# Pool's rotation chain reordered, the scaling moved behind it, and SP's queue order changed in a fused attention and expert kernel

### What does this kernel compute?

```python
# x: 4 x 1024 x 128, 16 heads of 64
q, k, v = x @ Wq.T + bq, x @ Wk.T + bk, x @ Wv.T + bv      # then split into heads
q = q * cos + rotate_half(q) * sin                          # the rotation
k = k * cos + rotate_half(k) * sin
attn = softmax(q @ k.T / 8)                                 # per head, 1024 x 1024
out = attn @ v
x = layernorm(x + out @ Wo.T + bo)
x = layernorm(x + shared_ffn(x) + routed_ffn(x))            # 8 experts, the best 2 of each token
```

### Which lines change?

`o_sum` and `recip` get a second pair of buffers, so that the outputs of two pairs are kept. In Pool's queue an even step runs sine q, bias k, cosine k, sum q, sine k, sum k; both scalings of a pair move to the end of the odd step, behind bias and cosine of the next q. In SP's queue `turn_over` moves from between `turn_maxima` and `maxima` to behind the swap. ScalarE's copy into `o_sum` waits for the scaling of four heads before instead of two.

```diff
-        o_sum = sb("o_sum", [P, 2, KT, DH + 1], F32)
-        recip = sb("recip", [P, 2, KT], F32)
+        o_sum = sb("o_sum", [P, 2, 2, KT, DH + 1], F32)
+        recip = sb("recip", [P, 2, 2, KT], F32)
...
                 if g + 1 < NB * NH:
                     turn_maxima(g + 1)
-                if g % 2 == 0 and n > 1:
-                    turn_over(n - 2)
-                if g + 1 < NB * NH:
                     sp.wait_ge(max_turned, g * 16 + 16)
                     maxima((g + 1) // 2 % 2, (g + 1) % 2)
...
                 if g % 2 and n + 3 < NB * PAIRS:
                     swap_biased(n + 3, 0)
+                if g % 2 == 0 and n > 1:
+                    turn_over(n - 2)
...
-                dve.tensor_copy(o_sum[:, hp, 4:8, :], o_view).then_inc(out_copied, 1)
+                dve.tensor_copy(o_sum[:, g // 2 % 2, hp, 4:8, :], o_view).then_inc(out_copied, 1)
...
-                dve.reciprocal(recip[:, hp, :], o_sum[:, hp, :, DH]).then_inc(rec_done, 1)
+                dve.reciprocal(recip[:, g // 2 % 2, hp, :], o_sum[:, g // 2 % 2, hp, :, DH]).then_inc(rec_done, 1)
...
-                if g > 1 and half == 0:
-                    act.wait_ge(scaled, g - 1)
-                act.activation(o_sum[:, g % 2, 4 * half:4 * half + 4, :], o_view, ACT.Copy).then_inc(out_copied, 1)
+                if g > 3 and half == 0:
+                    act.wait_ge(scaled, g - 3)
+                act.activation(o_sum[:, g // 2 % 2, g % 2, 4 * half:4 * half + 4, :], o_view, ACT.Copy).then_inc(out_copied, 1)
...
-                pool.tensor_tensor(to, o_sum[:, hp, :, 0:DH], recip[:, hp, :].unsqueeze(2).to_broadcast([P, KT, DH]),
+                pool.tensor_tensor(to, o_sum[:, g // 2 % 2, hp, :, 0:DH],
+                                   recip[:, g // 2 % 2, hp, :].unsqueeze(2).to_broadcast([P, KT, DH]),
                                    ALU.mult).then_inc(scaled, 1)
...
                 if g % 2 == 0:
                     rotate_sin(n, 0)
-                    if g > 1:
-                        scale(g - 2, 0)
-                    rotate_add(n, 0)
                     bias(n, 1)
                     rotate_cos(n, 1)
-                    if g > 1:
-                        scale(g - 1, 1)
+                    rotate_add(n, 0)
                     rotate_sin(n, 1)
                     rotate_add(n, 1)
-                elif n + 1 < NB * PAIRS:
-                    bias(n + 1, 0)
-                    rotate_cos(n + 1, 0)
+                else:
+                    if n + 1 < NB * PAIRS:
+                        bias(n + 1, 0)
+                        rotate_cos(n + 1, 0)
+                    if g > 1:
+                        scale(g - 3, 0)
+                        scale(g - 2, 1)
```

### What did one profiled run look like?

The page is one execution under the profiler, slowest core; times in us unless marked ns, Lnnn a source line. Parts: engine busy times, 40 slices in busy tenths (PEclk is TensorE's granted clock), DMA queues, the critical chain, the costliest instruction groups (busy, mean ns, idle before and its releaser), DMA issues.

```text
span 870.9 us, 20816 instructions
## 1 busy us (share of the span) xinstructions
PE 843.2 (97%) x8062; PEld 528.0 (61%) x8062; DVE 786.7 (90%) x1131; ACT 693.9 (80%) x1430; POOL 630.6 (72%) x399
## 2 busy tenths in 40 slices
PE   5979999999999999999999999999998999999997
PEld 1345555555555555555555555555565888888886
DVE  8969999999999999999999999999987767778876
ACT  3579999999999999999999999999997333333230
POOL 4578988888798888888889898887751555434454
PEclk7789999999999999999999999999999999999999
DMA  5153333333333333333333243333312323332233
GB/s 146 46 148 92 78 71 71 67 66 78 84 74 76 65 76 69 65 69 82 82 68 77 65 77 67 66 77 78 66 37 54 98 98 111 110 101 64 71 109 122
DMA packets 80100, 70.07 MB, mean 80 GB/s; under 512 B 53570, under 2 KB 58050, under 8 KB 79874
## 3 DMA queue, kind: packets, MB, share of 16 engines
q1 hardware_dynamic: 80002, 68.74, 32.4%
HBM read 22.99 MB, written 2.23 MB: 29 GB/s over the span
## 4 chain that ended last, share of the span: by engine, by line
POOL 44%; PE 26%; issue 18%; DVE 6%; DMA 3%; ACT 1%; SPq 1%; POOLq 0%; DVEq 0%; ACTq 0%
POOL qk_rope L1229 13%; POOL qk_cos L1218 13%; POOL qk_swap L1222 7%; POOL qk_raw L1211 7%; PE ring L764 5%; PE pE L764 5%; PE pO L798 4%; PE pE L798 4%; POOL stage L1205 3%; PE pE L602 2%; DVE nmax L877 2%; PE ring L472 2%; PE ring L573 1%; PE pO L500 1%; DMA nmax_t<-nmax 1%
## 5 line engine op out<-in xcount | busy, mean ns | idle before, releaser
L877 DVE TENSOR_REDUCE nmax<-ring 128x1 bf16<-128x1024 f32 x512 | 599.9, 1219 | 20.8 <-PE ring L472 13.4
L1159 ACT ACTIVATE prob<-pE 128x512 bf16<-128x512 f32 x1024 | 558.3, 710 | 11.3 <-PE pE L602 10.2
L602 PE MATMUL pE<-qk_aug 128*128 128x512 bf16 x1024 | 355.0, 382 | 7.4 <-ACT qk_raw L1111 3.4
L472 PE MATMUL ring<-qk_aug 128*128 128x512 bf16 x1024 | 312.1, 387 | 5.1 <-DVE qk_aug L868 2.4
L500 PEld LDWEIGHTS pO<-vt,prob 128*128 128x128 bf16 x4096 | 209.0, 98 | 121.4 <-ACT o_sum L1120 11.9
L500 PE MATMUL pO<-vt,prob 128*128 128x65 bf16 x4096 | 245.1, 194 | 0.4 <-ACT o_sum L1120 0.4
L1222 POOL TENSOR_TENSOR qk_swap<-qk_swap,sin 128x1024 bf16<-128x1024 bf16 x62 | 131.6, 2123 | 70.0 <-DMA qk_swap<-qk_raw 69.8
L602 PEld LDWEIGHTS pE<-qk_aug 128*128 128x128 bf16 x1024 | 99.2, 97 | 101.6 <-ACT prob L1159 44.4
L1218 POOL TENSOR_TENSOR qk_cos<-qk_raw,cos 128x1024 bf16<-128x1024 bf16 x62 | 131.7, 2124 | 9.0
L1229 POOL TENSOR_TENSOR qk_rope<-qk_cos,qk_swap 128x1024 bf16<-128x1024 bf16 x62 | 131.6, 2124 | 7.2 <-POOL qk_swap L1222 5.3
L472 PEld LDWEIGHTS ring<-qk_aug 128*128 128x128 bf16 x1024 | 87.1, 98 | 55.0 <-DVE nmax L877 14.0
(11 more groups left out here) (171 smaller groups left out, 792.9 us busy)
## 6 DMA issues: line engine op xcount, KB each, us to landing
arena<-gates SPq DMA_DIRECT2D x64, 256.0 KB, 5.3
qk_aug<-qk_rope SPq DMA_DIRECT2D x126, 128.0 KB, 2.3
qk_swap<-qk_raw SPq DMA_DIRECT2D x124, 128.0 KB, 2.3
out_dram<-sum SPq DMA_DIRECT2D x7, 256.0 KB, 2.3
raw_w<-in_w_upT SPq DMA_DIRECT2D x4, 384.0 KB, 3.4
qk_aug<-nmax_t SPq DMA_DIRECT2D x64, 2.0 KB
xtok<-in_xtok SPq DMA_DIRECT2D x1, 1024.0 KB
nmax_t<-nmax SPq DMA_TRANSPOSE x63, 2.3
```

The lines of the kernel that those rows point to most:

```text
L472: mm = pe.matmul(ring[:, r, half * 512:half * 512 + 512], q_aug[:, par, h, q * P:q * P + P], k_aug[:, par, h, half * 512:half * 512 + 512] ...
L602: pe.matmul(pE[:, at % SLOTS, :], k_aug[:, g // 2 % 2, g % 2, s % 8 * P:s % 8 * P + P], q_aug[:, g // 2 % 2, g % 2, s // 8 * HALF:s // 8 * ...
L877: dve.tensor_reduce(nmax[:, hp, q:q + 1], ring[:, r, :], AX.X, ALU.max, negate=True).then_inc(max_done, 1)
L1159: act.activation(prob[:, s % PBUF, :], pE[:, at % SLOTS, :], ACT.Exp, scale=SCALE).then_inc(e_done, 1)
```

### What were the times without the change?

| | before |
|---|---|
| device time, median of 3 | 870.95 us |
| the profiled execution: its time, its span | 872.65 us, 870.9 us |
| busy share of the span: PE, DVE, ACT, POOL | 97%, 90%, 80%, 72% |
| chain of waits that ended last, by engine | POOL 44%, PE 26%, issue 18% |
| ACT busy in each 80 us stretch from 100 to 580 us | 79.59 to 80.00 us |
| ACT instructions from 100 to 580 us (41 in a pair) | 1018, so 24.83 pairs in 480 us, 19.33 us a pair |
| ACT waiting for PE's scores, 20 to 700 us | 10.2 us, of it 0.7 us from 100 to 640 us |
| ACT's copies of q and k waiting for Pool's sum, 20 to 700 us | 3.5 us, once |

### What was expected?

The prediction took ScalarE to set the pace in the attention stage, one head pair every 19.3 us. It summed 871 + 12 (ScalarE's wait for Pool's q sum) - 4 (early stalls removed) = 879 us, range 866 to 890.

### Did it help?

The edit cost 1.6% of the run time.

The change made the kernel slower: 885.17 us against 870.95 us, a ratio of 1.0165 with a 95% interval of 1.0149 to 1.0181.

A forecast was written before the change was run, and what follows sets the result against it.

The forecast's parts named there:

- The chain against ScalarE's own work: Attention stage, second k copy to next q copy: 6.23 us through Pool against 5.60 us before; ScalarE waits about 0.63 us a pair.
- What is won back behind the wait: ScalarE's queue after the q copy: packed work of about 19.05 us in 19.3 us recovers part; net 0.4 us a pair.
- The term of 12 us: Attention stage: net loss of 0.4 us a pair from ScalarE's wait for Pool's q sum, over 29 pairs.
- That ScalarE sets the pace: Attention stage: ScalarE, not Pool, sets the pace, waiting 0.7 us for scores in 540 us; Pool waits 57.8 us for swapped rows.
- Four microseconds gained in the first pairs: First pairs: removing ScalarE's 3.5 us wait for Pool's sum and part of the waits before 100 us gains 4 us.
- The rival of about 865 us: Attention stage: score slots and DVE's ring absorb the 0.63 us, early stalls vanish; faster by over 0.3% was given 0.22.

### Why was the prediction right, and where it was not?

**The main cause.** The kernel went from 870.95 to 885.17 us because ScalarE's copy of the first q half of the next pair of heads waits for Pool's q sum, the last step of the rotation of q. The change put that sum behind the k bias and the k cosine, and the k bias waits for ScalarE's own second k copy, 5.61 us ahead of the q copy in ScalarE's queue. The chain copy, bias, cosine, sum takes 6.30 us, so ScalarE stands still in each pair, and with it TensorE's scores and DVE's maxima. Beside 873.32 us for the kernel before, measured again, the changed kernel with the sum alone put back took 870.28 us, and the kernel before with the sum alone moved took 886.89 us.

**The chain against ScalarE's own work: right.** Forecast were 6.23 us of chain against 5.60 us of ScalarE's own work between the two copies; measured 6.30 against 5.61. The missing 0.07 us is mostly the 0.09 us from the copy's end to the bias's start. With a scaling of Pool moved into the chain the pairs went from 20.00 to 20.99 us.

**What is won back behind the wait: right in kind.** I took 0.63 us a pair as lost and 0.25 of it as recovered (a pair of 19.3 us less 19.05 us of packed work on ScalarE), net about 0.4 us over 29 pairs. Measured were 0.69 lost and 0.15 recovered (from q copy to next second k copy 13.70 us instead of 13.85), 0.53 net against the usual pair of 19.46 us. The kernel before also had some uneven pairs, a mean of 19.55 us, so that against the mean it is 0.455 us, times 27 pairs 12.3 us.

The term of 12 us held, but with luck in its size. The 19.33 us a pair came from 1018 ScalarE instructions, the sum over six stretches of 80 us, in which one that crosses an edge counts twice. One stretch from 100 to 580 us has 1010, which is 19.5 us a pair. ScalarE's packed work was taken too small by much the same amount: as measured it is 5.61 and 13.70 us, 19.31 us, not 19.05. With the count alone put right, 0.44 us would have been recovered, 0.19 us a pair would have been left, and the term would have been some 5.5 us.

**That ScalarE sets the pace: only half right.** ScalarE showed 80.00 us busy in stretches of 80 us, but its records overlap, and it had the 0.15 us to spare. With the sum put back, the chain that ended last is 85% TensorE. That points to TensorE for the usual pair of 19.46 us, but no run separates the two: from 100 to 580 us of the kernel before TensorE was busy for 478.63 us and ScalarE for 479.49 us. What was right is that Pool does not set the pace, though it held 44% of the chain before; filling 46 us of its waiting gained nothing in the changed kernel.

**Four microseconds gained in the first pairs: the step that failed.** I counted on ScalarE's one early wait of 3.52 us for Pool's sum to vanish, and on a part of the other waits before 100 us. The timeline of ScalarE in the kernel before, 38 to 50 us, has that wait, and the one of the kernel after over the same stretch shows it longer:

```profile
46.80 0.60 ACT L1111 ACTIVATE qk_raw<-pE 128x512 bf16<-128x512 f32 x1 [3.52 <-POOL qk_rope L1229]
```

```profile
48.59 0.60 ACT L1110 ACTIVATE qk_raw<-pE 128x512 bf16<-128x512 f32 x1 [6.62 <-POOL qk_rope L1229]
```

Pool in the kernel after, 34 to 56 us:

```profile
41.00 2.13 POOL L1222 TENSOR_TENSOR qk_swap<-qk_swap,sin 128x1024 bf16<-128x1024 bf16 x1 [5.34 <-DMA qk_swap<-qk_raw]
43.10 1.12 POOL L1211 TENSOR_SCALAR qk_raw<-qk_raw,bqk 128x1024 bf16<-128x1024 bf16 x1
44.37 2.12 POOL L1218 TENSOR_TENSOR qk_cos<-qk_raw,cos 128x1024 bf16<-128x1024 bf16 x1
46.45 2.12 POOL L1229 TENSOR_TENSOR qk_rope<-qk_cos,qk_swap 128x1024 bf16<-128x1024 bf16 x1
```

The first pair's sum hangs on the swapped q rows, which arrive at about 41 us; no scaling is due yet, so the change takes nothing out ahead of the sum, and puts bias and cosine in, 46.45 - 43.10 = 3.35 us. The rule that I had used for the steady pairs applies here too, and I did not apply it. A part came back in the two pairs behind, so that by 84 us the changed kernel was 0.76 us late rather than 4 us early.

The sum's place is not all of it. In the changed kernel with the sum alone put back the early wait still stands, and is no shorter than before:

```profile
46.64 0.60 ACT L1110 ACTIVATE qk_raw<-pE 128x512 bf16<-128x512 f32 x1 [3.69 <-POOL qk_rope L1229]
```

There, too, the third pair's second k copy starts at 84.77 us, so in these profiled executions the rest of the change gained nothing in the first pairs. What makes the 0.76 us was not separated.

**The sum.** Forecast +12 - 4 = +8 us, measured +14.2 us of the medians, inside the range. The profiled executions differ by 12.3 us of span; the one of before, 872.65 us, lies 1.7 us above its median, and the traces cannot show that part.

**The rival of about 865 us: not borne out.** By it TensorE's three score slots (`pE`) and DVE's `ring` would take up the wait of each pair whole. They did not: between 100 and 640 us of the changed kernel TensorE waited 9.6 us for the q copy, and DVE 10.9 us for scores instead of 2.3.

The Trainium skill, PSUM — Partial Sum Buffer, section Engine vs sequencer instructions, calls the queues of ScalarE, VectorE and GpSimdE strict FIFO (first in, first out). The trace of the changed kernel agrees: the exponentials behind the q copy of 311.28 us start only after it, at 311.77 us, and Pool stands at the k bias for 2.68 us with a sum behind it whose inputs are there.

The Trainium skill, Perfetto Trace Analysis, section Identifying the Most-Contended Engine, has one look for the engine with the highest occupancy (busy share), and judges TensorE by other figures. Over the whole span that is DVE here, with 90% before and 89% after, and the shares of the two engines in the loop hardly moved: Pool's was 72% before and 71% after, ScalarE's 80% and 79%. From 100 to 580 us alone it is ScalarE, busy for 479.49 of 480 us before and 469.44 after, and between 100 and 640 us it waited 11.4 us for Pool's sum. So busy shares lead to this loop only when they are read for the stage by itself.

### What carries over to other kernels?

When an operation is moved on an engine with idle time, list who waits for its result, and add up the path from the last thing that its new predecessors wait for to that reader; compare it with the reader's own work over the same stretch. An engine's idle time is no slack for an operation that has been put behind the very thing the engine idles for. Two engines that hand work back and forth within one period form a chain. Its first 0.69 us beyond the reader's own work cost 0.53 us a pair here, and 0.99 us more of it cost the whole 0.99 us.

What evens out the few uneven pairs when the sum alone is put back in the changed kernel (19.55 to 19.46 us in the mean, 2.4 us over 27 pairs), Pool's late scalings or SP's earlier row, was not separated.

### What was not expected of the hardware?

The idle time that the profile shows is less than what the wait cost: 0.43 us stand in the bracket, 0.69 us were lost. ScalarE's records overlap, with starts 0.48 us apart and durations of 0.59 to 0.78 us, and the last record before the wait runs on into it. A gap on this engine is better measured from start to start. Under the wait the pairs were also steadier than without it: 26 of the 27 took 19.99 or 20.00 us and one 20.28 us, where in the kernel before most took 19.46 us and the others lay between 19.38 and 20.59 us.
